# The causal mask of the row maxima: from a TensorE product to VectorE's own instruction

## The chip, the cores and the metric

The kernel runs on the 8 cores of one Trainium2 chip. Each core runs the same program on its own rows of the input. The metric is the device time of one execution in microseconds, that of the slowest core. A core has five engines that run their own streams of instructions and wait for each other by semaphores: TensorE (PE; its weight loads are shown as PEld), VectorE (DVE), ScalarE (ACT), GpSimd (POOL) and SyncE (SP), which issues most of the DMAs.

## What is computed

One transformer block with adaptive layer norm: a modulation from `c`, a layer norm, causal grouped-query attention with rotary embedding, and a feed-forward part of low-rank experts chosen by a router. The sequence has 2048 tokens of 1024 values; there are 32 query heads of 32 values, and 8 key heads, each shared by 4 query heads. The change touches the scores' maxima alone:

```python
scores = jnp.einsum('bhqd,bhkd->bhqk', q, k_h) / math.sqrt(HEAD_DIM)
causal = jnp.triu(jnp.ones((t, t), dtype=bool), k=1)
scores = jnp.where(causal[None, None], jnp.finfo(scores.dtype).min, scores)
attn = jax.nn.softmax(scores, axis=-1)
ctx = jnp.einsum('bhqk,bhkd->bhqd', attn, v_h)
x = x + ga * (ctx.transpose(0, 2, 1, 3).reshape(b, t, D_OUT) @ Wo)
```

The softmax subtracts the largest allowed score of a row before the exponential. The kernel finds these maxima in a pass of their own.

## The kernel before

Each core owns 256 of the 2048 queries (every eighth token) and sees all keys, in an order in which its own tokens come first in each block of 128. First come the modulation, the layer norm's statistics and the projections of keys, values and queries (fp32 work split into a high and a low part); they go to DRAM and come back as `k_stack` and `q_stack`. Then come 8 groups `g`, one for each key head, of `NU` = 14 steps `u`. In each step TensorE makes scores of keys by queries in two of four PSUM banks (line 1351, with a mask of the last block at line 1355), ScalarE makes the exponentials `probs` (line 708), and some steps later TensorE multiplies them by the values (line 1374) and sums them by products with ones (lines 1389 and 1394), while GpSimd adds up the first seven blocks of a group itself (lines 1189 and 1194).

**The maxima.** For a group, the 4 x 256 rows of scores are cut into 8 subblocks `s` of 128 rows (4 heads by 32 queries) on the partitions. Subblock `s` needs the keys up to `256 (s + 1)`. `max_units()` cuts this into `NM` = 18 units of one PSUM bank (512 columns) each: 12 units of 512 keys below the diagonal, 4 units whose last 256 keys hold the diagonal, and 2 *pair units* that hold the 256 diagonal keys of two subblocks, one in each half of the bank. A nineteenth unit turns the 8 maxima of a row (`q_max`) by a transpose.

TensorE's `max_unit` fills the bank (line 1331) and, for a diagonal piece, adds the mask by a product of the identity with `mask_qk` (256 columns of 0 and -1e30 in bf16) onto the same bank (line 1334). Two banks, 4 and 5, take turns: a unit waits until VectorE has read the unit two before it (`max_read`, or `neg_ready` where that was a transpose). VectorE's `take_max` waits for `max_ready` and reduces the bank to one cell of `part_max` (line 873), or, for a pair unit, to two cells in one instruction (line 877). Behind the last unit it reduces the cells to `q_max` (line 882), which TensorE turns (line 1325); VectorE negates it into `neg_max` (line 866), SyncE copies it into `q_stack` as one more row, and the scores of that group come out with their maximum subtracted.

**The order** is written by hand. The tables `NEXT_MAX`, `AFTER_MAX` and `FIRST_MAX` say which units of the next two groups are made in which step; all of group 0 and the first eight of group 1 come ahead of the steps, between pieces of the last query projections (line 1237). TensorE issues a step's scores, then half of its maxima, then the values and sums of earlier steps, then the other maxima. VectorE has, besides the maxima, the reciprocals and the division of the group before (lines 889 and 894) and the gating of a block of output weights (`wo_raw`, line 1050), one after the other in one queue. In the early part VectorE also makes the modulation by an instruction that multiplies two tiles and sums the result (line 760).

Of the kernel before, what the change touches and what calls it, by code (L numbers as in the profile page):

```python
# [16 lines left out]
BF16 = mybir.dt.bfloat16  # L17
ALU = mybir.AluOpType
ACT = mybir.ActivationFunctionType
AX = mybir.AxisListType  # L20

CORES = 8
P = 128
# [10 lines left out]
OWNB = P // CORES  # L34
# [2 lines left out]
LN_EPS = 1e-5  # L37
SCORE_SCALE = float(HD) ** -0.5
MASKED = -1e30

KV_W = KVH * HD
HPU = P // HALF
# [39 lines left out]
SUBKEYS = SUB * CORES  # L82
# [24 lines left out]
CELLS = SUBS // 2  # L107
# [82 lines left out]
def build_program(nc, io, out):  # L190
# [5 lines left out]
    ctx = ExitStack()  # L196
# [7 lines left out]
    def tensor(where, name, shape, dt=F32):  # L204
        return where.enter_context(nc.sbuf_tensor(name, shape, dt))

    with ctx:

        ident = tensor(ctx, "identity", [P, P])
        small = tensor(ctx, "small_consts", [P, EXPERTS + 4 + BIAS_ROWS])  # L210
        masks = tensor(ctx, "masks_bf16", [P, P + OWNB + SUBKEYS], BF16)
        ones = tensor(ctx, "ones_sum", [P, HD])
        c_col = tensor(ctx, "c_col", [P, KT])
        c_exp = tensor(ctx, "c_exp", [P, KT])
# [10 lines left out]
        cell = tensor(ctx, "hold_cell", [P, 1])  # L225
# [6 lines left out]
        part_max = tensor(ctx, "part_max", [P, SUBS, CELLS])  # L232
# [518 lines left out]
        def _(dve):  # L751
# [107 lines left out]
            def take_max(g, m):  # L859

                at = MAX_AT[g, m]
                dve.wait_ge(max_ready, at + 1)
                bank = psum[:, 4 + at % 2]
                if m == NM:
                    wait_past(dve, neg_in, g * GRP * 16)
                    nc.vector.tensor_scalar(neg_max[:], bank[0:SUBS, 0:P], -1.0, None, ALU.mult).then_inc(neg_ready, 1)
                    return
                pieces = MAXES[m]
                if m == 0:
                    wait_past(dve, qmax_ready, g)  # L870
                if len(pieces) == 1:
                    s, key = pieces[0][0], pieces[0][1] // (2 * SUBKEYS)
                    ins = nc.vector.tensor_reduce(part_max[:, s, key:key + 1], bank, op=ALU.max, axis=AX.X)  # L873
                else:
                    cells = [s * CELLS + s // 2 for s, *_ in pieces]
                    dst = part_max[:].rearrange("p s e -> p (s e)")[:, cells[0]:cells[1] + 1:cells[1] - cells[0]]
                    ins = nc.vector.tensor_reduce(dst, bank.rearrange("p (e k) -> p e k", e=2), op=ALU.max, axis=AX.X)  # L877
                ins.then_inc(max_read, 1)
                if m == NM - 1:
                    dve.wait_ge(max_read, sum(1 for h, k in MAX_ORDER[:at + 1] if k < NM))  # L880
                    wait_past(dve, neg_ready, g)
                    nc.vector.tensor_reduce(q_max[:], part_max[:], op=ALU.max, axis=AX.X).then_inc(qmax_ready, 1)
# [321 lines left out]
        def _(pe):  # L1204
# [104 lines left out]
            def max_unit(g, m):  # L1309

                v, at = g % BUFS, MAX_AT[g, m]
                bank = psum[:, 4 + at % 2]
# [16 lines left out]
                    pe.wait_ge(stack_in[v], (g // BUFS + 1) * 4 * 16)  # L1329
                for s, key, n, col, diagonal in MAXES[m]:  # L1330
                    last = nc.tensor.matmul(bank[:, col:col + n], q_sub[g % 2][:, s], ks[v][0:STACK, key:key + n],  # L1331
                                            start=True, stop=not diagonal)
                    if diagonal:
                        last = nc.tensor.matmul(bank[:, col + n - SUBKEYS:col + n], ident_b, mask_qk, start=False, stop=True)  # L1334
                last.then_inc(max_ready, 1)

            def scores(t):
# [213 lines left out]
def shape_constants(core):  # L1551
# [15 lines left out]
    mask_kq = np.where(order[:P, None] > own_token[None, :OWNB], MASKED, 0.0)  # L1567
    consts = np.concatenate([np.eye(P, dtype=np.float32), small], axis=1)
    mask_qk = np.where(order[None, :SUBKEYS] > own_token[np.arange(P) % SUB][:, None], MASKED, 0.0)
    masks = np.concatenate([np.eye(P), mask_kq, mask_qk], axis=1).astype(mybir.dt.np(BF16))  # L1570
    return {"trig": trig[:, :, order], "trig_own": trig_own, "consts": consts, "masks": masks}


# [32 lines left out]
```

## Time and profile before

| what | before |
|---|---|
| median of the 2 runs shown | 470.04 us (465.85 and 474.24) |
| the profiled execution | 463.35 us |
| its span, slowest core | 461.3 us (cores: 449.6 to 461.3) |
| PE busy | 375.4 us, 81% |
| PEld busy | 266.8 us, 58% |
| DVE busy | 323.5 us, 70% |
| ACT busy | 162.0 us, 35% |
| POOL busy | 207.2 us, 45% |

All rows are of one profiled execution, on the slowest core; times are counted from the start of its span. A matmul's own row includes its way through the array, in which the next one is already under way, so rows of TensorE overlap and their sum is more than the time they take. In the chain that ended last each piece has only the time that it adds to the chain.

### The profile page before, as it was taken

What the parts mean: (1) busy time and instruction counts of PE and PEld (TensorE: products, weight loads), DVE (VectorE), ACT (ScalarE), POOL (GpSimd) and SP (SyncE); (2) the same over time, 40 slices, a digit from 0 to 9 for tenths busy, and PEclk for the clock granted to TensorE, in tenths of its full rate; (3) what the DMA queues carried; (4) which work ended last, traced back from release to release, by engine and by line L of the source; (5) the groups of instructions that cost most, each with busy time, mean ns of one, the idle gap of its engine ahead of it and who ended that gap; (6) DMA issues with size and microseconds to landing.
All of it is one profiled execution on the core that took longest, in us unless ns stands there. A gap on an engine that the chain in (4) does not pass through costs nothing.

```text
span 461.3 us, 8383 instructions; the slowest of 8 cores (449.6 to 461.3 us)
## 1 busy us (share of the span) xinstructions
PE 375.4 (81%) x3369; PEld 266.8 (58%) x3369; DVE 323.5 (70%) x549; ACT 162.0 (35%) x273; POOL 207.2 (45%) x141
## 2 busy tenths in 40 slices
PE   3019535899949987989679979999999999999996
PEld 3018402778828863867557546565655656566873
DVE  2559465999689797867575898878787768831275
ACT  3032302051133152252220444655455555554321
POOL 2415400265356350341110393959595867798200
PEclk9999856699969998979995998999999999999999
DMA  7997997698978938777690325350505141010202
GB/s 188 313 242 234 291 300 279 180 291 257 279 236 243 294 132 274 213 251 208 225 266 31 115 70 139 107 149 2 151 2 149 32 121 49 3 48 0 94 0 91
DMA packets 29798, 75.50 MB, mean 164 GB/s; under 512 B 3632, under 2 KB 13120, under 8 KB 28864
## 3 DMA queue, kind: packets, MB, share of 16 engines
q1 hardware_dynamic: 27024, 65.02, 46.2%
q0 software_dynamic: 2736, 9.96, 8.6%
q8 instruction: 26, 0.43, 0.4%
q14 instruction: 12, 0.10, 0.1%
HBM read 67.59 MB, written 7.35 MB: 162 GB/s over the span
## 4 chain that ended last, share of the span: by engine, by line
PE 34%; DVE 18%; DMA 10%; issue 3%; ACT 1%; SPq 1%; POOL 0%; DVEq 0%
PE psum_banks L1331 9%; PE psum_banks L1351 6%; PE psum_banks L1374 6%; PE psum_banks L1457 5%; DMA wmod_ring<-in_wmod_t 5%; DVE products L760 4%; DVE part_max L873 3%; DMA q_stack<-q_split 2%; DVE wo_raw L1050 2%; PE psum_banks L1389 2%; DMA x_rows<-in_x_rows 2%; PE psum_banks L1237 1%; PE psum_banks L1334 1%; DVE split_ring L765 1%; DVE rotated_lo L857 1%
## 5 line engine op out<-in xcount | busy, mean ns | idle before, releaser
L708 ACT ACTIVATE probs<-psum_banks 128x1024 f32<-128x1024 f32 (+6 forms) x112 | 76.2, 688 | 97.1 <-PE psum_banks L1355 91.6
L873 DVE TENSOR_REDUCE part_max<-psum_banks 128x1 f32<-128x512 f32 x128 | 85.1, 685 | 30.6 <-PE psum_banks L1334 19.9
L760 DVE CUSTOM_DVE_ANT_0 products<-wmod_ring,c_rows 128x1024 f32<-128x1024 f32 x48 | 80.9, 1686 | 32.2 <-DMA wmod_ring<-in_wmod_t 30.0
L1194 POOL TENSOR_TENSOR prob_sums<-prob_sums,probs 128x896 f32<-128x896 f32 (+4 forms) x40 | 80.8, 2020 | 6.1 <-ACT probs L708 0.5
L1331 PE MATMUL psum_banks<-k_stack,q_by_sub 96*128 96x512 f32 (+1 forms) x160 | 71.6, 471 | 12.3 <-DVE part_max L877 4.6
L1237 PE MATMUL psum_banks<-split_ring,w_kv 128*128 128x512 f32 x192 | 48.9, 414 | 24.6 <-DVE w_kv L765 24.6
L1145 POOL TENSOR_TENSOR rotated<-c_wide 128x256 f32<-128x256 f32 x12 | 13.6, 1135 | 118.0 <-DVE c_wide L852 87.3
L1128 POOL TENSOR_TENSOR split_ring<-raw_ring,split_ring 128x1024 fp32r<-128x1024 f32 x16 | 40.8, 2550 | 53.2 <-ACT split_ring L586 53.1
L1351 PE MATMUL psum_banks<-q_stack,k_stack 97*128 97x512 f32 (+4 forms) x192 | 58.3, 374 | 0.6 <-ACT probs L708 0.6
L1237 PEld LDWEIGHTS psum_banks<-split_ring,w_kv 128*128 128x128 f32 x192 | 37.9, 201 | 34.1 <-issue 25.7
L1237 PE MATMUL psum_banks<-w_kv,split_ring 128*128 128x256 f32 x384 | 51.9, 294 | 0.0
L1237 PEld LDWEIGHTS psum_banks<-w_kv,split_ring 128*128 128x128 f32 x384 | 49.0, 199 | 3.4 <-issue 2.2
L1331 PEld LDWEIGHTS psum_banks<-k_stack,q_by_sub 96*128 96x128 f32 x160 | 31.4, 200 | 26.1 <-DVE part_max L873 12.9
L1374 PE MATMUL psum_banks<-probs,v_all 128*32 128x256 f32 (+15 forms) x1024 | 41.8, 287 | 0.0
L1351 PEld LDWEIGHTS psum_banks<-q_stack,k_stack 97*128 97x128 f32 x192 | 34.2, 194 | 11.8 <-issue 6.5
L1237 PE MATMUL psum_banks<-x_own,split_ring 128*128 128x256 f32 x192 | 33.5, 332 | 1.9 <-DVE split_ring L765 1.9
L1237 PEld LDWEIGHTS psum_banks<-x_own,split_ring 128*128 128x128 f32 x192 | 30.6, 234 | 5.9 <-issue 3.0
L622 ACT ACTIVATE rotated_hi<-rotated 128x512 fp32r<-128x512 f32 x12 | 7.6, 630 | 70.6 <-POOL rotated L1146 70.6
L889 DVE RECIPROCAL o_rec<-psum_banks 128x64 f32<-128x64 f32 x32 | 16.5, 534 | 20.6 <-PE psum_banks L1394 20.6
L1374 PEld LDWEIGHTS psum_banks<-probs,v_all 128*32 128x32 f32 x1024 | 23.1, 110 | 12.7 <-issue 6.0
L1355 PE MATMUL psum_banks<-masks_bf 128*128 128x32 bf16 (+1 forms) x192 | 26.7, 192 | 0.0
L586 ACT ACTIVATE split_ring<-raw_ring 128x1024 fp32r<-128x1024 f32 x16 | 16.5, 1054 | 23.9 <-DMA raw_ring<-in_x_t 23.9
(144 smaller groups left out, 523.0 us busy)
## 6 DMA issues: line engine op xcount, KB each, us to landing
wmod_ring<-in_wmod_t SPq DMA_DIRECT2D x48, 512.0 KB, 7.2
raw_ring<-in_x_t POOLq DMA_DIRECT2D x16, 512.0 KB, 6.8
x_rows<-in_x_rows SPq DMA_DIRECT2D x16, 512.0 KB, 9.5
k_stack<-k_split SPq DMA_DIRECT2D x8, 512.0 KB, 5.3
wo_raw<-in_wo SPq DMA_DIRECT2D x8, 512.0 KB, 5.9
raw_ring<-in_wq SPq DMA_DIRECT2D x5, 512.0 KB, 5.3
v_all<-in_wkv SPq DMA_DIRECT2D x4, 512.0 KB, 12.5
trig<-in_trig SPq DMA_DIRECT2D x8, 256.0 KB, 8.4
```

What stands on the lines that cost most here:

```text
L586: nc.scalar.activation(split[:, q % SPLIT_RING, 0], raw[:, q % RAW_RING], ACT.Copy).then_inc(hi_done, 1)
L708: nc.scalar.activation(dst, src, ACT.Exp, scale=SCORE_SCALE).then_inc(prob_ready, 1)
L760: nc.vector.tensor_tensor_reduce(junk[:], wm[:, i % MOD_RING], c_bc[:], 1.0, 0.0, ALU.mult, ALU.add, accum_out=mod[:, m:m + 1]).then_inc(w ...
L873: ins = nc.vector.tensor_reduce(part_max[:, s, key:key + 1], bank, op=ALU.max, axis=AX.X)
L1128: nc.gpsimd.tensor_tensor(split[:, q % SPLIT_RING, 1], raw[:, q % RAW_RING], split[:, q % SPLIT_RING, 0].bitcast(F32), ALU.subtract).then_ ...
L1194: nc.gpsimd.tensor_tensor(acc[:, :, kb * OWNB:], first, tile(kb), ALU.add).then_inc(sum_added, 1)
L1237: last = nc.tensor.matmul(dst, lhs(l, kt), rhs(r, kt), start=first and i == 0, stop=False)
L1331: last = nc.tensor.matmul(bank[:, col:col + n], q_sub[g % 2][:, s], ks[v][0:STACK, key:key + n], start=True, stop=not diagonal)
L1351: nc.tensor.matmul(dst, ks[v][:, kb * P:(kb + 1) * P], qs[v][:, j:j + per_bank, OWN - w:], start=True, stop=False)
L1355: last = nc.tensor.matmul(dst, ident_b, mask, start=False, stop=True)
L1374: last = nc.tensor.matmul(psum[j * HD:(j + 1) * HD, bank, OWN - w:OWN], v_all[:, kb, g * HD:(g + 1) * HD], probs[:, t % NP, at + j * w:at ...
L1457: last = nc.tensor.matmul(psum[:, PROJ_BANK[t] + half], l[:, g, rows], r[:, g, cols], start=g == 0 and i == 0, stop=g == KVH - 1 and i == 2)
```

## The change

VectorE adds the mask in the instruction that takes the maximum. TensorE's mask product goes; the scores' product alone fills the bank. For a diagonal piece VectorE runs `tensor_tensor_reduce`, which adds `mask_qk` to the piece of the bank, writes the sum back to the same place in PSUM, and keeps the maximum of it in an accumulator that goes to the cell. A unit of 512 columns with the diagonal in its last half takes a mask of 512 columns, whose first 256 are zero; the mask tile becomes 256 columns wider for it. A pair unit takes two such instructions of 256 columns in place of one reduction of both halves. Pieces without a diagonal are reduced as before.

```diff
+LOWEST = -3e38
-        masks = tensor(ctx, "masks_bf16", [P, P + OWNB + SUBKEYS], BF16)
+        masks = tensor(ctx, "masks_bf16", [P, P + OWNB + 2 * SUBKEYS], BF16)
...
-                if len(pieces) == 1:
-                    s, key = pieces[0][0], pieces[0][1] // (2 * SUBKEYS)
-                    ins = nc.vector.tensor_reduce(part_max[:, s, key:key + 1], bank, op=ALU.max, axis=AX.X)
-                else:
-                    cells = [s * CELLS + s // 2 for s, *_ in pieces]
-                    dst = part_max[:].rearrange("p s e -> p (s e)")[:, cells[0]:cells[1] + 1:cells[1] - cells[0]]
-                    ins = nc.vector.tensor_reduce(dst, bank.rearrange("p (e k) -> p e k", e=2), op=ALU.max, axis=AX.X)
+                for s, key, n, col, diagonal in pieces:
+                    cell = part_max[:, s, key // (2 * SUBKEYS):key // (2 * SUBKEYS) + 1]
+                    if diagonal:
+                        ins = nc.vector.tensor_tensor_reduce(bank[:, col:col + n], bank[:, col:col + n], mask_qk[:, 2 * SUBKEYS - n:], 1.0, LOWEST,
+                                                             ALU.add, ALU.max, accum_out=cell)
+                    else:
+                        ins = nc.vector.tensor_reduce(cell, bank, op=ALU.max, axis=AX.X)
                 ins.then_inc(max_read, 1)
...
                     last = nc.tensor.matmul(bank[:, col:col + n], q_sub[g % 2][:, s], ks[v][0:STACK, key:key + n],
-                                            start=True, stop=not diagonal)
-                    if diagonal:
-                        last = nc.tensor.matmul(bank[:, col + n - SUBKEYS:col + n], ident_b, mask_qk, start=False, stop=True)
+                                            start=True, stop=True)
...
-    masks = np.concatenate([np.eye(P), mask_kq, mask_qk], axis=1).astype(mybir.dt.np(BF16))
+    masks = np.concatenate([np.eye(P), mask_kq, np.zeros((P, SUBKEYS)), mask_qk], axis=1).astype(mybir.dt.np(BF16))
```

On TensorE, in the steps of a group just behind the transpose of `q_max` (line numbers of the changed program differ by one), there stands before:

```order
L1355 MATMUL psum_banks<-masks_bf 128x2x16 x2
L1331 MATMUL psum_banks<-k_stack,q_by_sub 128x512
L1334 MATMUL psum_banks<-masks_bf 128x256
L1351 MATMUL psum_banks<-q_stack,k_stack 128x512
```

and, two steps on, for a pair unit:

```order
L1331 MATMUL psum_banks<-k_stack,q_by_sub 128x256
L1334 MATMUL psum_banks<-masks_bf 128x256
L1331 MATMUL psum_banks<-k_stack,q_by_sub 128x256
L1334 MATMUL psum_banks<-masks_bf 128x256
L1374 MATMUL psum_banks<-probs,v_all 32x160 x4
```

In the changed program the same two places read:

```order
L1354 MATMUL psum_banks<-masks_bf 128x2x16 x2
L1332 MATMUL psum_banks<-k_stack,q_by_sub 128x512
L1350 MATMUL psum_banks<-q_stack,k_stack 128x512
```

```order
L1332 MATMUL psum_banks<-k_stack,q_by_sub 128x256 x2
L1373 MATMUL psum_banks<-probs,v_all 32x160 x4
```

The masks of the maxima are gone, nothing else changed its place; the masks of the scores (1355 before) stay on TensorE.

On VectorE, around the division and the gating of a group, there stands before:

```order
L873 TENSOR_REDUCE part_max<-psum_banks 128x1
L894 TENSOR_TENSOR o_full<-psum_banks,o_rec 128x256
L1050 TENSOR_TENSOR wo_raw<-wo_raw,gate_rows_bc 128x1024
L877 TENSOR_REDUCE part_max<-psum_banks 128x2
L873 TENSOR_REDUCE part_max<-psum_banks 128x1 x10
L877 TENSOR_REDUCE part_max<-psum_banks 128x2
```

and in the changed program (ISA is the new instruction, and behind each stands the read of its accumulator):

```order
L878 TENSOR_REDUCE part_max<-psum_banks 128x1
L895 TENSOR_TENSOR o_full<-psum_banks,o_rec 128x256
L1051 TENSOR_TENSOR wo_raw<-wo_raw,gate_rows_bc 128x1024
L875 ISA psum_banks,part_max<-psum_banks,masks_bf 128x256
L875 ISA part_max 128x1
L875 ISA psum_banks,part_max<-psum_banks,masks_bf 128x256
L875 ISA part_max 128x1
L878 TENSOR_REDUCE part_max<-psum_banks 128x1
L875 ISA psum_banks,part_max<-psum_banks,masks_bf 128x512
L875 ISA part_max 128x1
L878 TENSOR_REDUCE part_max<-psum_banks 128x1 x4
```

A pair unit is four rows there instead of one, a whole diagonal unit two instead of one, and the order of the units is the same.

## Rows read from the trace of the kernel before

**Rows 1.** Busy time of each engine by stage; the header names the columns.
```profile
core 1: us, PE busy (x) PEld busy (x) DVE busy (x) ACT busy (x) POOL busy (x), PEclk, DMA share, GB/s
237.00:257.00 20.00, 17.93 (x74) 12.69 (x73) 13.23 (x23) 3.07 (x4) 0.00 (x0) 0.74 0.30 87
266.00:280.00 14.00, 10.77 (x124) 6.95 (x122) 13.03 (x20) 4.97 (x8) 10.45 (x5) 0.88 0.18 58
300.00:400.00 100.00, 94.51 (x1349) 59.71 (x1352) 77.11 (x122) 53.89 (x78) 70.13 (x43) 1.00 0.29 75
```

**Rows 2.** Chain by line: windows 226 to 258, 258 to 300, 300 to 345, 345 to 400.
```profile
by line: DMA q_stack<-q_split 31.6%; PE psum_banks L1237 21.0%; PE psum_banks L1331 17.5%; DVE part_max L873 10.0%; PE psum_banks L1334 3.8%; issue 3.8%; PE psum_banks L1306 2.5%; DVE rotated_lo L857 2.2%; PE psum_banks L1351 2.1%; ACT rota
...
by line: PE psum_banks L1331 19.0%; DVE products L760 12.1%; PE psum_banks L1351 11.5%; PE psum_banks L1374 10.8%; DVE part_max L873 8.2%; DMA q_split<-rotated_hi 4.8%; DVE wo_raw L1050 4.7%; issue 3.8%; PE psum_banks L1334 3.4%; PE psum_ba
...
by line: PE psum_banks L1331 23.3%; PE psum_banks L1351 15.0%; PE psum_banks L1374 14.7%; DVE part_max L873 11.0%; DVE wo_raw L1050 8.8%; PE psum_banks L1389 4.7%; issue 4.0%; PE psum_banks L1334 3.2%; DVE part_max L877 2.7%; DVE up L1055 2
...
by line: PE psum_banks L1331 28.8%; PE psum_banks L1351 17.6%; PE psum_banks L1374 15.3%; DVE wo_raw L1050 7.2%; DVE part_max L873 6.4%; PE psum_banks L1389 4.9%; PE psum_banks L1334 3.8%; issue 3.0%; PE psum_banks L1355 2.6%; PE psum_banks
```

**Rows 3.** Chain in order of time, one group: start us, us added, engine and line.
```profile
334.33 0.14 PE psum_banks L1334
...
334.50 0.70 DVE part_max L873
...
335.22 0.20 DVE q_max L882
...
337.53 0.14 PE psum_banks L1334
...
337.69 0.62 DVE part_max L873
...
339.72 1.98 DVE wo_raw L1050
341.69 0.61 DVE part_max L877
...
342.85 0.13 PE psum_banks L1334
...
347.82 0.12 PE psum_banks L1334
...
351.43 0.12 PE psum_banks L1334
...
351.67 0.13 PE psum_banks L1334
...
352.59 0.50 PE psum_banks L1331
...
363.08 0.61 DVE part_max L877
```

**Rows 4.** The mask product by line (ns min/median/max); the reduction's group (mean ns).
```profile
L1334 PE MATMUL psum_banks<-masks_bf x64: 283/284/437, 228.5 to 398.4; 128*128 128x256 bf16 x64
...
L873 DVE TENSOR_REDUCE part_max<-psum_banks 128x1 f32<-128x512 f32 x128 | 85.1, 685 | 30.6 <-PE psum_banks L1334 19.9 <-PE psum_banks L1331 8.5
```

**Rows 5.** VectorE in order of time, the modulation's instruction: start us, us, instruction.
```profile
219.10 1.22 DVE L760 CUSTOM_DVE_ANT_0 products<-wmod_ring,c_rows 128x1024 f32<-128x1024 f32 x1
220.24 0.09 DVE L760 DVE_READ_ACCUMULATOR2_ANT modulation<- 128x1 f32 x1
220.24 1.41 DVE L765 SCALAR_TENSOR_TENSOR split_ring<-raw_ring,scale_attn,split_ring 128x512 fp32r<-128x512 f32 x2
...
270.30 2.71 DVE L760 CUSTOM_DVE_ANT_0 products<-wmod_ring,c_rows 128x1024 f32<-128x1024 f32 x1
```

**Rows 6.** GpSimd and VectorE in order of time around the division.
```profile
336.94 6.17 POOL L1194 TENSOR_TENSOR prob_sums<-prob_sums,probs 128x768 f32<-128x768 f32 x3
...
339.31 0.41 DVE L894 TENSOR_TENSOR o_full<-psum_banks,o_rec 128x256 f32<-128x256 f32 x1
339.63 2.06 DVE L1050 TENSOR_TENSOR wo_raw<-wo_raw,gate_rows_bc 128x1024 f32<-128x1024 f32 x1
```

## The prediction

> **What bounds the kernel now.** I read the windows by stage first, then the chain of work that ended last, then the rows of the instructions that the change touches. The mask products of the maxima run from 228.5 to 398.4 us [rows 4]. Through the attention steps TensorE is the busiest engine: 94.5 us of 100 between 300 and 400 us, at a granted clock of 1.00, against 77.1 on VectorE [rows 1]. Before that, in the last projections, the clock is lower (0.74 from 237 to 257 us, 0.88 from 266 to 280). A busy share does not say which engine sets the end, so the chain decides. The reader is to see in it that it changes engines: most of a group of heads runs on TensorE, but from the first maxima of a group to the pair unit behind the gating of the output weights it lies on VectorE [rows 3]. One turn of this pattern takes 21.4 us (the pair unit L877 stands at 341.69, the next one at 363.08). The mask products L1334 are on this chain in nearly all of their places. Their share is 3.8, 3.4, 3.2 and 3.8% of four stretches of 32, 42, 45 and 55 us [rows 2]: 1.22 + 1.43 + 1.44 + 2.09 = **6.2 us**.
>
> **The change, part by part.** *Removed:* 64 mask products (8 for each of 8 groups). A row reads 284 ns [rows 4], but products overlap; what one adds to the chain is 0.12 to 0.14 us at the full clock [rows 3]. If nothing else changed, 6.2 us would go. In one regular group the eight masks are: the last unit of a group (334.33, 0.14), the first unit of the next (337.53, 0.14), a pair unit ahead of L877 at 341.69 whose two masks are not on the chain, a diagonal unit at 342.85 (0.13) and one at 347.82 (0.12), and a pair unit at 351.43 and 351.67 (0.12 + 0.13) [rows 3]. That is 0.78 us of 21.4. Behind 257 us the chain holds 4.96 us of masks, or 6.4 such groups; 1.22 us lie ahead of that.
>
> *Added, whole diagonal units (32):* instead of a reduction over 512 elements VectorE now runs a sum-and-maximum over the same 512, and a read of its accumulator. The trace has the same pair of instructions at L760 with 1024 elements: it starts at 219.10, the accumulator read at 220.24, and the next work also at 220.24 [rows 5]. So 1024 elements hold the engine for 1.14 us, the read costs the next instruction nothing, and the result is complete after about 1.22. With half the elements (0.53 us less) that is 0.61 us of the engine and 0.69 to the end. The reduction it replaces takes 0.685 [rows 4] and lets the next one start after 0.61 to 0.62 (the pieces at 337.69 and 341.69 [rows 3]). I cost it at nothing. Only where the next VectorE instruction waits for it, ahead of q_max at 335.22, may the read show; I put 0.05 there (bounds: 0, and the 0.09 of the read).
>
> *Added, pair units (16):* one reduction becomes two instructions of 256 elements. The nearest row is o_full: 256 elements from a PSUM bank and an SBUF tile, 0.41 long, next start after 0.32 [rows 6]. Two cost 0.64 to 0.66 of the engine instead of 0.61, and about 0.75 instead of 0.69 until the bank is released: +0.06 each, +1.0 us for 16, most of it on the chain (L877 itself, or the product that waits for it at 352.59 [rows 3]).
>
> *Not in the trace:* a VectorE instruction that writes a PSUM bank, and one with a bf16 input. Below, I exclude a gain on the reduction's own rate: it passes 512 elements in 0.61 us, as L760 does per element. Above, the slowest rows of the L760 form bound it: 2.71 us for 1024 elements while GpSimd is at work [rows 5]. They read two SBUF tiles; the new one reads one, as o_full does, which takes 0.41 at 339.31 while GpSimd is busy from 336.94 on [rows 6]. I take the undisturbed value, since o_full is nearer.
>
> *Waits:* none is added. Each unit still releases its bank once, after its last instruction. The matmuls that wait for a bank two units back arrive 0.12 us earlier, but VectorE also starts 0.12 to 0.14 earlier, having no mask to wait for. Only behind a pair does the release gain less than TensorE does: 0.25 - 0.06. In the VectorE part from 337.69 to 342.35 nothing is won beyond its earlier start; the gating of 1.98 us and the pair keep their length, so the pair's +0.06 is lost there. What would uncover more is a slower new instruction, priced below. The mask tile grows by 256 zero columns of bf16, 64 KB more in a load that is needed 200 us later; it stays hidden.
>
> *Sum:* -6.2 + 1.0 + 7 x 0.05 = -4.85, so **-4.9 us**, against the profiled execution's own 463.35 us (span 461.3 and 2.05 around it): 458.5. The two runs shown are 465.85 and 474.24, median 470.04, so the profiled execution lies below both. The same step from the median gives 465.1, from the lower run 461.0. I state 461.
>
> **A rule weighed.** The row says that the engine starts its next instruction 0.08 us before the last one's row ends, accumulator read or not [rows 5]. The Trainium skill (VectorE: DVE Perf Modes, "The DRAIN you can't avoid" and "Rules for kernel authors") says that the next instruction does not start until the pipeline is empty, and advises to keep the number of instructions low; that speaks against splitting one reduction into four instructions. By the overlap that the trace shows the sum is -4.9 us; without it, see the second rival.
>
> **The rivals.**
> *1. The new instruction runs slowly (ends on the other side).* Writing the bank, or GpSimd's traffic, could hold it at the rate of the slow L760 rows: 2.71 against 1.14, or +0.7 us per 512 elements while GpSimd works, 70.1 us of 100 [rows 1, 5], so about +0.46 for a whole unit or a pair. It lands on the chain in five places of a group (before q_max, before o_rec, L877, and the two units whose release TensorE awaits): +2.3 us against the 0.6 saved (0.78 less 0.05 and twice 0.06), +1.7 per group, 6.4 groups +10.9, less 1.2 in the early stretch: +9.7, about 473 from the profiled time. The gain of 0.6 is used up when each of the five places is 0.12 us longer. Against it: o_full.
>
> *2. No overlap between VectorE's instructions.* Then a whole unit holds the engine 0.69 + 0.09 instead of 0.61, a pair 2 x (0.41 + 0.09) = 1.0. Per group: before q_max -0.14 + 0.14, before o_rec -0.14 + 0.17, pair L877 +0.39, the two diagonal units -0.13 and -0.12 + 0.09, the other pair -0.25 + 0.31: together +0.3. 6.4 groups give +2.0, less 1.2 early: +0.8, no change, 464. Against it: 219.10 to 220.24 [rows 5].
>
> *3. The clock.* In the stretches at 0.74 and 0.88 [rows 1] TensorE loses mask products too (12 of the 64 are issued in the projections, before the steps begin). If its full clock comes earlier there (waits are shorter), the 20 us at 0.74 could give back some 3.5 us more: 455. If the thinner work keeps it at half for longer, 4 us are lost: 462. The rows show the level, not what would move it. After 280 us TensorE is busy nearly throughout, and I expect 1.00 as now.
>
> *4. More than the chain's share.* If all 64 products counted, the eight of the pairs ahead of L877 too, and pairs cost nothing, 8 us go: 455, -1.7%. I don't expect it, since those pairs wait for VectorE and not for TensorE.
>
> **How the numbers follow.** My forecast (3 to 6.5 us less) 0.55; no overlap 0.12; slow instruction 0.10; clock 0.14, half either way; more than the chain 0.09. The forecast's -4.9 us is -1.1%, within the 2% that a measurement of this kernel can about tell from no change. Over 2% faster needs 9.3 us: rival 4 or the clock's gain on top of the forecast, with some spread of the runs: 0.14. Over 2% slower: the slow instruction and a little of the clock: 0.11. Same: 0.75. The range: low end 453 (463.35 - 6.2 - 3.5, rounded down), high end 470, which takes in the forecast from the higher run (474.24 - 4.9 = 469.3) and most of no change; the slow instruction's 473 is left out.
>
> **What would show it.** Right: L1334 gone; the pair of new rows at 0.69 with 512 elements and 0.41 with 256, the next VectorE instruction 0.61 and 0.33 behind their start; a turn of the pattern 20.8 instead of 21.4 us; the same clock of 1.00 from 300 to 400. Rows of 1 us or more for the new instruction would make rival 1 true; a next start only at the end of the accumulator read, rival 2; another granted clock between 237 and 280 us, rival 3. A turn below 20.5 us would mean that the masks cost TensorE more than the chain shows. The prediction is wrong altogether if the turn does not shorten although the new rows have these lengths: then something else that I have not named, ScalarE's or GpSimd's work on the probabilities, sets the turn.

## The result and the profile after

The change makes the kernel slightly slower: 472.57 us median of 43 runs (466.65 to 484.75) against 469.60 of 42 runs of the kernel before. The ratio is **1.0077, interval 1.0053 to 1.0101**: by the 2% of the prediction no change, but a loss that can be measured, where 4.9 us less had been forecast. Some executions of either kernel run in a second, slower state; the ratio leaves these out, the two medians do not. The profiled execution takes 472.25 us, its slowest core (7) 470.5, against 463.35 and 461.3. The two profiles lie further apart than the ratio says, because the profiled execution of the kernel before was faster than all of the 42 (463.83 to 489.54). Line numbers of the changed kernel are one higher on VectorE and GpSimd; on TensorE the product of a maximum is at line 1332, and the later lines are one lower.

| | before | after |
|---|---|---|
| ratio to before | 1 | 1.0077 (1.0053 to 1.0101) |
| span, slowest core of the profiled execution | 461.3 us | 470.5 us |
| PE, DVE, POOL busy | 375.4, 323.5, 207.2 us | 375.2, 327.0, 206.4 us |
| a turn of the attention steps at full clock (gating to gating) | 21.40 us | 21.37 us |
| granted clock from 300 to 400 us, 8 cores | 1.00 on all | 0.88 to 0.97 |

**Where the 9.2 us between the two spans lie.** The gatings cut the steps into turns, so first and last of the eight show how long the steps took. Timelines of VectorE, gatings alone; before, core 1, and after, core 7 (start us, us, line):

```profile
279.37 1.21 DVE L1050 TENSOR_TENSOR wo_raw<-wo_raw,gate_rows_bc 128x1024 f32<-128x1024 f32 x1
...
414.15 3.14 DVE L1050 TENSOR_TENSOR wo_raw<-wo_raw,gate_rows_bc 128x1024 f32<-128x1024 f32 x1 [0.61 <-DMA wo_raw<-in_wo]
```
```profile
281.96 1.21 DVE L1051 TENSOR_TENSOR wo_raw<-wo_raw,gate_rows_bc 128x1024 f32<-128x1024 f32 x1
...
321.02 2.29 DVE L1051 TENSOR_TENSOR wo_raw<-wo_raw,gate_rows_bc 128x1024 f32<-128x1024 f32 x1
347.79 1.58 DVE L1051 TENSOR_TENSOR wo_raw<-wo_raw,gate_rows_bc 128x1024 f32<-128x1024 f32 x1
...
423.72 2.74 DVE L1051 TENSOR_TENSOR wo_raw<-wo_raw,gate_rows_bc 128x1024 f32<-128x1024 f32 x1 [1.01 <-DMA wo_raw<-in_wo]
```

Before: 414.15 - 279.37 = 134.78 us; after: 141.76. So 7.0 of the 9.2 us arise in the steps, 2.6 ahead of them (281.96 against 279.37), and the tail behind is 0.4 shorter (46.8 against 47.1). One single turn of core 7, from 321.02 to 347.79, takes 26.77 us; the clock is why.

**The clock.** Windows by stage, the same columns as [rows 1], core 7 after:

```profile
core 7: us, PE busy (x) PEld busy (x) DVE busy (x) ACT busy (x) POOL busy (x), PEclk, DMA share, GB/s
237.00:257.00 20.00, 15.71 (x54) 11.45 (x55) 11.84 (x29) 3.07 (x4) 0.40 (x1) 0.67 0.44 129
266.00:280.00 14.00, 10.08 (x108) 6.02 (x100) 12.55 (x25) 5.89 (x10) 12.88 (x6) 0.92 0.25 77
300.00:400.00 100.00, 91.39 (x1239) 59.00 (x1238) 75.95 (x158) 50.38 (x76) 67.92 (x40) 0.91 0.29 75
...
325.70:339.30 13.60, 13.60 (x158) 9.21 (x149) 7.02 (x14) 3.54 (x5) 3.65 (x3) 0.50 0.49 127
```

TensorE is busy for all of the last 13.60 us, at half its clock (1.2 GHz). Such stretches, 3.4 to 13.7 us long, stand between 300 and 400 us on all 8 cores after, on average 11.1 us a core, of which 8.1 lie ahead of the sixth gating; on no core before. A turn with the shortest of them takes 22.73 to 22.76 us in place of 21.37.

**The new instructions** are as forecast, but not the accumulator's read. Line 875 of core 7 (ns min/median/max), then VectorE on core 1 around the gating, in order of time; these answer to [rows 4] and [rows 6]:

```profile
L875 DVE CUSTOM_DVE_ANT_0 psum_banks<-psum_banks,masks_bf x64: 418/572/700, 231.3 to 407.4; 128x512 f32<-128x512 f32 x32, 128x256 f32<-128x256 f32 x32
L875 DVE DVE_READ_ACCUMULATOR2_ANT part_max<- x64: 128/141/145, 231.9 to 408.0; 128x1 f32 x64
```
```profile
364.05 0.41 DVE L895 TENSOR_TENSOR o_full<-psum_banks,o_rec 128x256 f32<-128x256 f32 x1
364.38 2.33 DVE L1051 TENSOR_TENSOR wo_raw<-wo_raw,gate_rows_bc 128x1024 f32<-128x1024 f32 x1
366.63 0.42 DVE L875 CUSTOM_DVE_ANT_0 psum_banks<-psum_banks,masks_bf 128x256 f32<-128x256 f32 x1
366.97 0.14 DVE L875 DVE_READ_ACCUMULATOR2_ANT part_max<- 128x1 f32 x1
366.97 0.46 DVE L875 CUSTOM_DVE_ANT_0 psum_banks<-psum_banks,masks_bf 128x256 f32<-128x256 f32 x1
367.35 0.14 DVE L875 DVE_READ_ACCUMULATOR2_ANT part_max<- 128x1 f32 x1
367.35 0.68 DVE L878 TENSOR_REDUCE part_max<-psum_banks 128x1 f32<-128x512 f32 x1
368.08 0.70 DVE L875 CUSTOM_DVE_ANT_0 psum_banks<-psum_banks,masks_bf 128x512 f32<-128x512 f32 x1
368.70 0.14 DVE L875 DVE_READ_ACCUMULATOR2_ANT part_max<- 128x1 f32 x1
```

A unit of 512 elements takes 0.70, and its read starts 0.62 behind its start; 256 elements take 0.42 and 0.46, and the next starts after 0.34 and 0.38. The read takes 0.14 where the modulation's took 0.09 [rows 5]. So a pair unit runs from 366.63 to 367.49, 0.86 us, where one reduction took a median of 0.69. And the gating, 2.06 before [rows 6], takes 2.33.

**What TensorE does there.** With no masks to issue it is done with the products of the pair unit earlier, and then waits. The view of waits of TensorE (engine, line, waited for: us in total, times, longest us), core 1, from 300 to 400 us, before and after (before, line 877 is the pair unit alone; after, line 875 stands for pair and whole units, so the longest waits compare):

```profile
PE psum_banks L1331 <- DVE part_max L877: 1.4, 4, 0.4
```
```profile
PE psum_banks L1332 <- DVE part_max L875: 6.2, 10, 1.1
```

All 17 half-clock stretches after begin 1.0 to 1.6 us behind such a wait for the pair unit. Over the 8 cores there are 34 such waits in this window, 1.03 to 1.07 us long; the other 17 have no stretch behind them. TensorE also waits once in a turn for `q_max`, after for 0.81 and before for 0.73 to 0.75 us, and no stretch follows that wait; its line before:

```profile
PE psum_banks L1325 <- DVE q_max L882: 3.7, 5, 0.7
```

In the chain that ended last (core 7) the part around the pair unit reads, to be laid beside [rows 3] (us added behind the start):

```profile
366.48 0.62 DVE psum_banks L875
367.10 0.14 DVE part_max L875
367.23 0.41 DVE o_rec L890
...
368.11 0.41 DVE o_full L895
368.51 2.22 DVE wo_raw L1051
370.74 0.34 DVE psum_banks L875
371.14 0.32 DVE psum_banks L875
371.57 0.50 PE psum_banks L1332
```

The gating has 2.22 on the chain in place of 1.98. What the masks gave up ahead of it, the gating takes.

### The profile page after: what moved, and what is told of

It is laid out like the page before. It is cut to its first block, busy times and chain, and to the rows that moved or that the text cites. A ratio compares the mean times of both kernels' runs of the same rounds, so it can differ in the third digit from the quotient of the medians.

```text
span 470.5 us, 8335 instructions; the slowest of 8 cores (453.2 to 470.5 us)
## 1 busy us (share of the span) xinstructions
PE 375.2 (80%) x3305; PEld 267.0 (57%) x3305; DVE 327.0 (70%) x629; ACT 161.7 (34%) x273; POOL 206.4 (44%) x141
## 4 chain that ended last, share of the span: by engine, by line
PE 32%; DVE 17%; DMA 10%; issue 4%; POOL 2%; ACT 1%; SPq 1%; DVEq 0%; POOLq 0%; ACTq 0%
PE psum_banks L1332 9%; PE psum_banks L1350 6%; PE psum_banks L1373 6%; PE psum_banks L1456 5%; DVE products L761 4%; DMA wmod_ring<-in_wmod_t 3%; DVE psum_banks L875 3%; POOL prob_sums L1195 2%; DMA q_stack<-q_split 2%; DVE wo_raw L1051 2%; PE psum_banks L1388 2%; DMA x_rows<-in_x_rows 2%; DMA raw_ring<-in_wq 2%; PE psum_banks L1238 1%; DVE rotated_lo L858 1%
## 5 line engine op out<-in xcount | busy, mean ns | idle before, releaser
L761 DVE CUSTOM_DVE_ANT_0 products<-wmod_ring,c_rows 128x1024 f32<-128x1024 f32 x48 | 82.2, 1713 | 32.1 <-DMA wmod_ring<-in_wmod_t 23.9
L878 DVE TENSOR_REDUCE part_max<-psum_banks 128x1 f32<-128x512 f32 x96 | 64.2, 685 | 13.0 <-PE psum_banks L1332 12.0
L1238 PE MATMUL psum_banks<-split_ring,w_kv 128*128 128x512 f32 x192 | 50.4, 423 | 24.9 <-DVE w_kv L766 24.9
L1238 PEld LDWEIGHTS psum_banks<-split_ring,w_kv 128*128 128x128 f32 x192 | 39.1, 207 | 34.9 <-issue 26.1
L875 DVE CUSTOM_DVE_ANT_0 psum_banks<-psum_banks,masks_bf 128x512 f32<-128x512 f32 (+1 forms) x64 | 35.3, 572 | 26.4 <-PE psum_banks L1332 26.0
L1350 PEld LDWEIGHTS psum_banks<-q_stack,k_stack 97*128 97x128 f32 x192 | 36.7, 202 | 13.8 <-issue 7.6
L1373 PE MATMUL psum_banks<-probs,v_all 128*32 128x256 f32 (+15 forms) x1024 | 42.9, 293 | 0.0
L1238 PE MATMUL psum_banks<-x_own,split_ring 128*128 128x256 f32 x192 | 31.3, 318 | 3.0 <-DVE split_ring L766 3.0
L1238 PEld LDWEIGHTS psum_banks<-x_own,split_ring 128*128 128x128 f32 x192 | 29.1, 222 | 7.3 <-DVE split_ring L766 3.4
```

The costliest lines, as they stand in the source:

```text
L761: nc.vector.tensor_tensor_reduce(junk[:], wm[:, i % MOD_RING], c_bc[:], 1.0, 0.0, ALU.mult, ALU.add, accum_out=mod[:, m:m + 1]).then_inc(w ...
L875: ins = nc.vector.tensor_tensor_reduce(bank[:, col:col + n], bank[:, col:col + n], mask_qk[:, 2 * SUBKEYS - n:], 1.0, LOWEST, ALU.add, ALU ...
L878: ins = nc.vector.tensor_reduce(cell, bank, op=ALU.max, axis=AX.X)
L1238: last = nc.tensor.matmul(dst, lhs(l, kt), rhs(r, kt), start=first and i == 0, stop=False)
L1350: nc.tensor.matmul(dst, ks[v][:, kb * P:(kb + 1) * P], qs[v][:, j:j + per_bank, OWN - w:], start=True, stop=False)
L1373: last = nc.tensor.matmul(psum[j * HD:(j + 1) * HD, bank, OWN - w:OWN], v_all[:, kb, g * HD:(g + 1) * HD], probs[:, t % NP, at + j * w:at ...
```

## The experiments

Two questions: why does a turn at full clock not get shorter, and why does the clock fall? For the first, the **GpSimd theory**: the gating is held by a GpSimd addition that is under way; GpSimd's chain of additions has no masks in it, so VectorE's earlier start only makes the gating longer. The rival there: VectorE's new instructions eat the gain. For the second, the **theory of the products**: the mask products kept TensorE at work where it now waits, and with that its clock. The rival there is that the new instruction, by its writes to the bank or its slower release, brings the clock down. The expectations call these theory G, theory C and theory A in this order (G for GpSimd, C for the products, A for VectorE's slower answer). Each turn below is the median over the 8 cores of the profiled execution's second, fourth and fifth turn at full clock; the third is longer in every kernel (21.62 before, 21.75 after) and is left out. The clock is the granted one from 300 to 400 us on the 8 cores.

**No mask at all (no_mask).** The kernel before without the products; the maxima then run over masked keys too, and the scores are scaled by a quarter to stay finite.

```diff
-                                            start=True, stop=not diagonal)
-                    if diagonal:
-                        last = nc.tensor.matmul(bank[:, col + n - SUBKEYS:col + n], ident_b, mask_qk, start=False, stop=True)
+                                            start=True, stop=True)
```

> The kernel before without its 64 mask products and without the new VectorE instruction: every unit is reduced as before. (Left out: the mask of the maxima; and the scores are scaled by a quarter of their factor so that no row of probabilities vanishes; the output is another.) Theory C (the products themselves kept TensorE's clock up in the steps): the granted clock between 280 and 400 us falls below 1.00 on most cores, as in the changed kernel; a turn of the pattern at full clock is about 20.7 us instead of 21.4; the time ends within 3 us of before, either side. Theory A (VectorE's longer answer, by the accumulator read and the pair's two instructions, makes TensorE wait, and the clock falls for that wait): the clock stays 1.00 on all cores from 280 to 400 us and the time is 4 to 6 us below before.

Measured: ratio 1.0106 (1.0028 to 1.0184). This kernel does strictly less work than the kernel before and is no faster. Its turn is 21.16 us, 0.24 shorter, about what the two diagonal units behind the pair are worth [rows 3] (0.13 + 0.12), and neither the 0.78 of all eight masks nor the 0.7 expected. Its gatings and TensorE's waits (core 5), and one stretch behind a gating:

```profile
361.11 2.55 DVE L1050 TENSOR_TENSOR wo_raw<-wo_raw,gate_rows_bc 128x1024 f32<-128x1024 f32 x1
```
```profile
PE psum_banks L1331 <- DVE part_max L877: 4.4, 4, 1.1
```
```profile
365.50:368.90 3.40, 3.40 (x38) 2.85 (x38) 1.25 (x3) 0.56 (x2) 2.56 (x2) 0.50 0.02 5
```

The gating has grown to 2.55 and TensorE waits up to 1.1 us for the pair, without any new instruction on VectorE. On 7 of 8 cores the clock falls in the steps, as after. So neither loss needs the new instruction, and both rivals fall as the main cause.

**The products kept as idle work (idle_product).** The changed kernel, with the product of the identity and the mask issued ahead of the scores' product, which overwrites it.

```diff
+                    if diagonal:
+                        nc.tensor.matmul(bank[:, col + n - SUBKEYS:col + n], ident_b, mask_qk[:, SUBKEYS:], start=True, stop=True)
                     last = nc.tensor.matmul(bank[:, col:col + n], ...)
```

> The changed kernel with the mask product still issued, but ahead of the scores' product, which overwrites it: TensorE has all its old work, VectorE has the new instructions. Theory C: granted clock 1.00 between 280 and 400 us on all cores; a turn of 21.6 to 21.9 us; the time 1 to 3 us above before, for the new instructions alone. Theory A: the clock falls in the steps on most cores as in the changed kernel, and the time is 5 us or more above before, since TensorE has lost what it had saved too.

Measured: 1.0015 (0.9969 to 1.006), clock 1.00 on all 8 cores, turn 21.42, gating 2.12. The clock is back with work that computes nothing. That the kernel is faster for it is likely, but its interval and that of the changed kernel (from 1.0053) still overlap. The turn is below the 21.6 to 21.9 expected. TensorE's wait for the pair (the first line of it, core 1) is back to 0.7 us at most:

```profile
PE psum_banks L1333 <- DVE part_max L875: 2.8, 4, 0.7
```

**One kind of unit alone (whole_only, pairs_only).** The changed kernel with the mask left on TensorE for the pair units, or for the whole units.

```diff
+                    on_pe = diagonal and len(MAXES[m]) == 2    # pairs_only: == 1
...
-                                            start=True, stop=True)
+                                            start=True, stop=not on_pe)
+                    if on_pe:
+                        last = nc.tensor.matmul(bank[:, col + n - SUBKEYS:col + n], ident_b, mask_qk[:, SUBKEYS:], start=False, stop=True)
```

> Only the 32 whole diagonal units take the mask on VectorE; the pair units keep their two mask products and their one reduction. Theory C: half of the products are back, so half-clock stretches between 280 and 400 us are rarer than in the changed kernel but may be there; time between 3 us below and 2 us above before. Theory A: the pair's two instructions were the larger part of VectorE's longer answer, so the clock stays 1.00 on all cores and the time is 1.5 to 3 us below before.

> Only the 16 pair units take the mask on VectorE, by two instructions each; the whole diagonal units keep their product and their reduction. Theory C: again half of the products are back, so half-clock stretches are rarer than in the changed kernel, about as many as with the whole units alone; time between 1 us below and 4 us above before. Theory A: nearly all half-clock stretches of the changed kernel are there, and the time is 3 us or more above before.

Measured: whole units alone 1.0045 (0.9988 to 1.0102), turn 21.20, gating 2.22; pairs alone 1.0004 (0.9954 to 1.0053), turn 21.57, gating 2.14. The clock stays at 1.00 in both. The theory of the products had left room for some half-clock stretches in either; the rival had none in whole_only, but with a gain of 1.5 to 3 us that did not come, and nearly all of them in pairs_only. TensorE's longest wait for the pair is 0.6 us in whole_only and 0.9 in pairs_only (core 1), against 1.1 in the changed kernel:

```profile
PE psum_banks L1333 <- DVE part_max L875: 5.1, 9, 0.9
```

By turns the two add up: -0.20 and +0.17 give -0.03, which is the change's 21.37 against 21.40. So the pairs cost 0.17 of a turn, and the whole units give 0.20, not the 0.53 (0.78 - 0.25) that they have on the chain. The 0.20 of whole_only is not seen in its time; what its early stages do to that is taken up below.

**The gating moved (before_gate12, after_gate12, whole_gate12).** In all groups but the last the gating goes to the later step of the first group, where GpSimd's additions are done, and the copy of the block behind it.

```diff
-                if u == (GATE_AT if g else GATE_FIRST):
+                if u == (GATE_AT if g == KVH - 1 else GATE_FIRST):
...
-                if u == (WO_AT if g else WO_FIRST):
+                if u == (WO_AT if g == KVH - 1 else WO_FIRST):
```

> The kernel before with the gating of the output weights three steps later (step 12 instead of 9 in all groups but the last, as the first group has it; ScalarE's copy of it in step 13 instead of 11). Theory G (the gating is held by GpSimd's additions, so VectorE's part of a turn has an end of its own that an earlier start does not move): the gating falls into a stretch in which GpSimd is idle and takes about 1.2 us instead of 2.05, and a turn of the steps shortens from 21.4 to 20.6 us or less; time 3 to 6 us below before, unless the clock falls. Rival (the gating's place is not what bounds the turn): the turn stays at 21.2 to 21.6 us.

> The changed kernel with the gating moved in the same way. Theory G: at the full clock its turn is now shorter than that of the kernel before with the moved gating, by the 0.3 to 0.6 us that the masks were to save, so 20.0 to 20.4. Theory C (the missing products let TensorE's clock fall where it waits for VectorE): with that wait shortened the half-clock stretches behind the second gating become fewer than in the changed kernel, which has them on all 8 cores. Rival: turn of 21.2 to 21.4 as in the changed kernel, and half clock on all cores.

> The mask on VectorE for the whole diagonal units alone, and the gating moved. Theory G: turn at full clock 0.2 to 0.4 us below that of the kernel before with the moved gating; theory C: no half clock behind the second gating, as with the whole units alone. If both hold it is the fastest kernel so far, 4 to 8 us below before. Rival: no more than 1 us below before.

Measured:

| gating moved in | ratio | turn | gating |
|---|---|---|---|
| the kernel before | 0.9991 (0.9946 to 1.0036) | 21.03 | 1.22 |
| the changed kernel | **0.9918 (0.9877 to 0.9959)** | 20.31 | 1.22 |
| the changed kernel, masks of pairs on TensorE | 0.9952 (0.9907 to 0.9997) | 20.65 | 1.22 |

All three keep the clock at 1.00 from 300 to 400 us. The changed kernel then has none of the 64 products either, but TensorE's longest wait for a unit of maxima is 0.2 us (core 1): so it is the wait, and not the missing products by themselves, that goes with the loss of clock. Outside that window the products are no safeguard: before_gate12, which has them all, has 13.7 us at half clock across the first gating on four cores (3.4 to 6.8 before), and 3.4 us more on these behind 400 us. That may be why its shorter turn does not show in its time; its turn also misses the 20.6 expected. whole_gate12 was expected 4 to 8 us below before and is about 2.

With the gating out of the way the change is worth 21.03 - 20.31 = 0.72 us of a turn, close to the 0.78 of the masks on the chain, and after_gate12 beats both kernels of this study: 467.45 us against 470.84 of before on the same chip. (By time the ratios of the kernels with the moved gating, 0.9991 and 0.9918, have intervals that just overlap.) There the pairs gain as well (20.65 to 20.31), though their release is as slow as ever. GpSimd's additions of one group on core 1, in the changed kernel with the gating in its old place, and with it moved:

```profile
354.83 0.24 POOL L1190 COPY prob_sums<-probs 128x64 f32<-128x64 f32 x1 [5.09 <-PE psum_banks L1393]
355.21 2.25 POOL L1195 TENSOR_TENSOR prob_sums<-probs 128x960 f32<-128x960 f32 x1
357.61 10.51 POOL L1195 TENSOR_TENSOR prob_sums<-prob_sums,probs 128x896 f32<-128x896 f32 x5
```
```profile
349.34 0.24 POOL L1190 COPY prob_sums<-probs 128x64 f32<-128x64 f32 x1 [2.24 <-PE psum_banks L1393]
349.72 2.24 POOL L1195 TENSOR_TENSOR prob_sums<-probs 128x960 f32<-128x960 f32 x1
352.11 9.70 POOL L1195 TENSOR_TENSOR prob_sums<-prob_sums,probs 128x896 f32<-128x896 f32 x5
```

The gating in its old place takes 0.81 us of GpSimd's five additions too.

**GpSimd's additions cut (before_noadd, after_noadd).** The gating stays in its old place; GpSimd's additions of blocks 2 to 6 shrink to one cell. If only the place in the queue mattered, this should change nothing.

```diff
-                    nc.gpsimd.tensor_tensor(acc[:, :, kb * OWNB:], first, tile(kb), ALU.add).then_inc(sum_added, 1)
+                    n = GRP if kb == 1 else 1
+                    w = width(kb) if kb == 1 else 1
+                    nc.gpsimd.tensor_tensor(acc[:, 0:n, kb * OWNB:kb * OWNB + w], first[:, 0:n, 0:w], tile(kb)[:, 0:n, 0:w], ALU.add).then_inc(sum_added, 1)
```

> The kernel before, with GpSimd's additions of blocks 2 to 6 cut to one cell each (their semaphores stay, the sums are left incomplete, and the scores are scaled by a quarter so that no sum is zero). The gating stands in its old place. If a GpSimd addition under way is what holds the gating: gating about 1.2 us in place of 2.05, TensorE's longest wait for the pair unit 0 to 0.1 in place of 0.4 us, a turn at full clock 21.0 in place of 21.40 (as with the moved gating, 21.03). If the gating is long by itself, or by its place in VectorE's queue: 2.05 us, wait 0.4 and turn 21.4 as now.

> The same cut of GpSimd's additions in the changed kernel. If a GpSimd addition holds the gating: gating about 1.2 us in place of 2.31, TensorE's longest wait for the pair unit 0.1 to 0.2 in place of 1.1 us, a turn at full clock 20.3 in place of 21.37, so 0.7 below the same cut of the kernel before, and a granted clock of 1.00 from 300 to 400 us on all cores. If not: gating 2.3, turn 21.4, and half-clock stretches as in the changed kernel.

Measured: the gating is 1.22 and 1.21 in its old place, TensorE's longest wait for a maxima unit falls from 1.1 to 0.2 in the changed kernel, the clock stays at 1.00. The turn is 20.87 before and 20.27 after the change. Gatings of the changed kernel with the cut, and its line of waits, both core 1:

```profile
356.68 1.21 DVE L1051 TENSOR_TENSOR wo_raw<-wo_raw,gate_rows_bc 128x1024 f32<-128x1024 f32 x1
376.94 1.21 DVE L1051 TENSOR_TENSOR wo_raw<-wo_raw,gate_rows_bc 128x1024 f32<-128x1024 f32 x1
```
```profile
PE psum_banks L1334 <- DVE part_max L875: 1.2, 6, 0.2
```

The GpSimd theory holds: the gating is short when the additions go, as it is when the gating goes away from them. Without additions to wait for, the change shortens a turn by **0.60 us, just what the prediction had worked out** (0.78 less 0.17 to 0.18). By time the changed kernel with the cut has 0.9771 of before (0.9687 to 0.9856), but that includes the additions left out; the four times of the other one lie from 458.55 to 467.72 us, too far apart to set the two against each other, so the turn decides here.

**Idle products where TensorE waits (after_fill11).** The changed kernel with four products of identity and mask in step 11 of the first six groups, into the bank that the scores overwrite.

```diff
+                if u == 11 and g < KVH - 2:
+                    for _ in range(4):
+                        nc.tensor.matmul(psum[:, SCORE_BANK[t], 0:SUBKEYS], ident_b, mask_qk[:, SUBKEYS:], start=True, stop=True)
```

> The changed kernel, and in step 11 of the first six groups TensorE does four products of the identity by 256 mask columns into a bank that the step's scores then overwrite; they stand just ahead of its wait for VectorE's pair unit and cost the turn next to nothing. Theory C: the granted clock is 1.00 on all cores behind the second gating, the turn stays at 21.35 to 21.5 us, and the time comes back to within 1.5 us of before. Rival (the clock falls for the waits themselves, or for VectorE's new instruction): half-clock stretches on most cores as in the changed kernel, 3 us or more above before.

Measured: 0.998 (0.9941 to 1.0019), clock 1.00 on all 8 cores, turn 21.38, gating 2.31, longest wait for the pair 0.6. The turn at full clock is the changed kernel's own, only the half-clock stretches are gone, and with them the loss. So the theory of the products is shown from both sides: take the products away from the kernel before and the clock falls (no_mask), put work of no use into the wait of the changed kernel and it stays. after_gate12 and after_noadd narrow it: without the products, but also without the wait, the clock stays too.

## Why the prediction was wrong

**The step that failed** is "In the VectorE part from 337.69 to 342.35 nothing is won beyond its earlier start; the gating of 1.98 us and the pair keep their length". The earlier start was there; the gating did not keep its length. It waits for the GpSimd addition under way and ends about 1.1 us behind it. With that, 0.53 of the 0.78 us that the masks have in a turn (0.14 + 0.14 + 0.12 + 0.13, the four places ahead of the gating) were counted as saved and are not. GpSimd on core 1, before and after, in order of time; the gatings beside them are in [rows 6] and in the row at 364.38 above:

```profile
329.83 0.24 POOL L1189 COPY prob_sums<-probs 128x64 f32<-128x64 f32 x1 [5.32 <-PE psum_banks L1394]
...
338.90 1.71 POOL L1194 TENSOR_TENSOR prob_sums<-prob_sums,probs 128x704 f32<-128x704 f32 x1
...
340.75 2.35 POOL L1194 TENSOR_TENSOR prob_sums<-prob_sums,probs 128x640 f32<-128x640 f32 x1
```
```profile
363.92 1.70 POOL L1195 TENSOR_TENSOR prob_sums<-prob_sums,probs 128x704 f32<-128x704 f32 x1
```

Before: the addition ends at 340.61, the gating at 341.69, 1.08 later. After: 365.62 and 366.71, 1.09 later. On all 8 cores of both kernels each of the 101 gatings longer than 1.3 us starts while an addition is under way and ends 1.08 to 1.09 us behind it. The gating's end hangs on GpSimd and not on its own start. GpSimd works through from its copy, which TensorE's sums release, to that end: 10.78 us before (329.83 to 340.61), 10.79 after (354.83 to 365.62). The pair, the last unit and the first unit whose masks the chain shows at 351.43, 351.67, 334.33 and 337.53 [rows 3] are made between a copy and the gating, beside these additions, so taking their masks away moves nothing. The turns add up with this: from the copy to TensorE's restart behind the pair it was 342.35 - 329.83 = 12.52 us, and is 367.54 - 354.83 = 12.71, which is the pair's slower release; the rest, with the two diagonal units at 342.85 and 347.82, gives some 0.2 back. [rows 6] had GpSimd's row of additions right beside the 2.06 us of the gating, and the row of the first group's gating, 1.21 us at 279.37, was there to compare with; I read the gating as a fixed price.

The Trainium skill (SBUF — State Buffer, "Who interferes with whom") says that VectorE and GpSimd share a port pair, that this pair is an exclusive lock, that a VectorE instruction with two SBUF inputs contends over it with a GpSimd instruction that reads SBUF, and that the order of issue decides who blocks. The trace agrees: the gating has two such inputs, ends 1.08 to 1.09 us behind the addition and takes 1.21 to 1.22 where there is none. By the same section the new instruction, with one SBUF input, does not contend, and none of its 32 rows of 512 elements is above 0.70 us.

**The other steps.** *Price of a mask on the chain, 0.12 to 0.14 us, 0.78 a group:* right; the turns say 0.72 with the gating moved. *Sum of 6.4 such groups:* wrong by the step above; at full clock a turn gains 0.03, not 0.6, so of the -4.9 us some 3.7 never come (6.4 x 0.57). *Whole unit at nothing:* right for the engine (0.62 to the next start); the read's 0.14 makes it 0.05 to 0.06 longer ahead of q_max, as I had put there. *Pair unit +0.06:* mis-sized. Its release takes 0.86 and not 0.75, and pairs_only's turn says +0.17. I had taken 0.32 and 0.09 from o_full and L760's accumulator read; the new ones have 0.34 to 0.38 and 0.14. *The forecast's clock, "After 280 us TensorE is busy nearly throughout, and I expect 1.00 as now":* wrong, and worth about as much as the whole loss. Core 1's timeline has TensorE idle for 1.07 us, to 367.54, for the pair unit (0.35 before, to 342.35), and then:

```profile
core 1: us, PE busy (x) PEld busy (x) DVE busy (x) ACT busy (x) POOL busy (x), PEclk, DMA share, GB/s
364.40:368.60 4.20, 3.13 (x39) 2.12 (x37) 4.15 (x8) 2.61 (x6) 4.06 (x3) 1.00 0.00 0
368.60:372.00 3.40, 3.40 (x38) 2.72 (x38) 1.26 (x4) 0.68 (x2) 2.51 (x2) 0.50 0.02 5
372.00:378.00 6.00, 5.96 (x126) 3.82 (x124) 4.43 (x9) 2.91 (x3) 0.31 (x2) 1.00 0.95 231
```

The loss of speed comes behind the wait, in a stretch in which TensorE is busy throughout. The clock's part of the result is the change less the change with the clock kept: 1.0077 against 1.0015 and 0.998, so 0.6 to 1.0%, or 3 to 5 us. The Trainium skill (TensorE: Matmul & The Clock Gate, "A second HAM failure mode: psum-queue depth-cycling") tells of a kernel whose short idle times between groups of matmuls, as it goes round its PSUM banks, let the clock swing between its two levels; the trace agrees in that the stretch at 0.50 stands behind 1.07 us of idle time between two products of the maxima, whose two banks take turns.

*The base:* the stated 461 us starts from a profiled execution (463.35) below all 42 others; from their median of 469.60 the same -4.9 gives 464.7. So of the 11.6 us between 461 and 472.57, 3.7 are the base, 4.9 the gain that did not come and 3.0 the loss.

**The rivals.** The slow instruction did not come (0.70 us, not 1 or more). Its price was mis-stated: the slowest row of L760 in the kernel before takes 3.71 us, not 2.71, and (2.71 - 1.14) / 2 at 70% is 0.55, not 0.46, which makes 476 us of the 473. Nor did the missing overlap (the next starts 0.08 us before the last row's end), nor more than the chain's share. The clock came, but in the steps, where I had excluded it. The sentence on what would make the prediction wrong altogether did come true: the turn does not shorten although the new rows have their lengths, and GpSimd's work on the probabilities is what sets it.

**What stays open.** Ahead of the steps the clock differs from run to run and kernel to kernel. From 200 to 290 us the mean over 8 cores is 0.90 before, 0.89 after, 0.86 in whole_only, 0.85 in pairs_only and 0.84 without masks, but also 0.87 in before_gate12, which has all of them, and 0.85 in after_fill11. That may be why whole_only's shorter turns don't show in its time and where the 1.2 us forecast for the early stretch went; one profile each does not tell, and no run tried it alone. Why 17 of the 34 waits of just over 1 us are followed by half clock and the other 17 are not stays open as well, and so does why the third turn is longer.

## What to carry to other kernels

A chain of waits shows what is on the path, not what lies right beside it: before counting a saving, follow the engines that run parallel to it, and ask of each long instruction whether its duration is its own (the same instruction elsewhere in the trace tells: 1.21 us against 2.06). A wait that a change opens on TensorE is not free even if the turn is no longer than before: here the clock fell behind half of such waits (17 of 34); the saving has to be spent in the same edit, here by moving the gating, which makes of a loss of 0.8% a gain of 0.8%.

## What the runs showed of the hardware

- An elementwise VectorE instruction with two SBUF inputs (128x1024) takes 1.21 to 1.22 us alone, and longer if a GpSimd addition is under way as it starts: a median of 2.06 before, 2.31 after and 2.55 in no_mask from 300 to 400 us, and 3.14 for the last gating of the kernel before; it ends 1.08 to 1.09 us behind that addition, on every core before and after. The addition behind it pays too: 2.35 us for 640 elements, where the same addition takes 1.55 with the gating moved (after_gate12).
- The read of the accumulator takes 0.14 us behind the sum-and-maximum that writes a PSUM bank, and 0.09 behind the one that writes SBUF [rows 5]; the main instruction runs at about the same rate in both (1.22 us for 1024 elements there, 0.70 for 512 here, so 0.52 for 512 more).
- Taking 64 short products from TensorE, with waits of 1.03 to 1.07 us in their place, brought its clock down to 1.2 GHz for an average of 11.1 us a core between 300 and 400 us, in stretches that begin 1.0 to 1.6 us behind such a wait. Adding some back that compute nothing kept it at 2.4 GHz (0.998 of before against 1.0077), and so did taking the wait away by moving the gating (after_gate12).
